# Row tiles of 64 + 64 tokens in a Perceiver block, with the expert FFN of the first tile issued inside the self-attention of the second

### What does this kernel compute?

```python
x = x + xattn(layernorm(x), ctx)      # x 256 x 256, ctx 4096 x 256, one head
x = x + self_attn(layernorm(x))       # groups of 64 tokens, 16 heads, causal, q and k rms-normed
x = x + ffn(x)                        # as below

def ffn(x):                           # 2 micro-batches of 128 tokens, 8 experts, 16 tokens each
    xa = layernorm(x) @ attn_w + attn_b + x
    g = xa.reshape(2, 8, 16, 256)                 # micro-batch, expert, token
    h = gelu(einsum("metd,edf->metf", g, w1) + b1)
    y = einsum("metf,efd->metd", h, w2) + b2      # w1 256 x 1024, w2 1024 x 256 per expert
    return gelu(y @ next_w + next_b)
```

### What does the change do?

A tile now holds 64 rows of either micro-batch, so tile 0 holds all tokens of experts 0 to 3. `x` is loaded, and each output tile stored, by two transfers of 64 partitions in place of one of 128. FFN group 0 is issued between the steps of tile 1's self-attention, in place of the `warm` matmuls, and its last layer (`finish(0)`) inside group 1. The orders on ScalarE and VectorE follow. The w2 of expert 0 takes the place of the w1 of expert 4 among the early loads. PSUM banks of the FFN are assigned anew.

```diff
+            tiled = x[0].rearrange("(m t r) d -> m r t d", m=MICRO, t=TT)
+            for m in range(MICRO):
+                sp.dma_start(x_sb[m * MR:(m + 1) * MR], tiled[m]).then_inc(ld_x, 16)
             sp.dma_start(wk_sb, halves(xWk)).then_inc(ld_wk, 16)
...
             for t in range(TT):
                 sp.wait_ge(out_ready, t + 1)
-                sp.dma_start(out[0, t * P:(t + 1) * P, :], xres[:, t, :]).then_inc(stored, 16)
-            sp.wait_ge(stored, 16 * TT)
+                for m in range(MICRO):
+                    at = m * P + t * MR
+                    sp.dma_start(out[0, at:at + MR, :], xres[m * MR:(m + 1) * MR, t, :]).then_inc(stored, 16)
+            sp.wait_ge(stored, 16 * TT * MICRO)
...
-                    last = transpose(xaT_bank[t][:, dc * P:(dc + 1) * P], rows[:, t, dc:D:DC])
+                    by_expert = xaT_bank[t][:, dc * P:(dc + 1) * P].rearrange("p (j m i) -> p m j i", m=MICRO, i=TPE)
+                    last = transpose(by_expert, rows[:, t, dc:D:DC])
                 last.then_inc(xaT_done, 1)
...
+            x_attn(0)
             turn_a(1, 0)
-            x_attn(0)
             turn_a(1, 1)
-            self_values(1, 0)
-            self_values(1, 1)
             turn_xa(0)
-            warm(bank[4], 3)
-            turn_yn(1)
-            warm(bank[4], 3)
-            project_y(1)
-            warm(bank[4], 3)
-            turn_x2(1)
-            warm(bank[4], 2)
-            x_attn(1)
-            warm(bank[4], 4)
-            turn_xa(1)
-
-
-            def first(g, h):
+
+            def first(g, h, dc):
                 n = g * FH + h
-                if n == 0:
-                    pe.wait_ge(xaT_ready, TT)
-                for dc in range(DC):
-                    for j in range(EG):
-                        e = g * EG + j
-                        if h == 0 and dc == 0:
-                            pe.wait_ge(ld_w1[e], 16)
-                        last = mm(f1_bank[n][j * QUAD:(j + 1) * QUAD, :], xaT[:, dc, e * QUAD:(e + 1) * QUAD],
-                                  w1_of(e)[:, dc * DFF + h * HALF:dc * DFF + (h + 1) * HALF],
-                                  start=(dc == 0), stop=(dc == DC - 1))
-                last.then_inc(f1_done, 1)
+                if h == 0 and dc == 0:
+                    pe.wait_ge(xaT_ready, g + 1)
...
+                for j in range(EG):
+                    e = g * EG + j
+                    if h == 0 and dc == 0:
+                        pe.wait_ge(ld_w1[e], 16)
+                    last = mm(f1_bank[n][j * QUAD:(j + 1) * QUAD, :], xaT[:, dc, e * QUAD:(e + 1) * QUAD],
+                              w1_of(e)[:, dc * DFF + h * HALF:dc * DFF + (h + 1) * HALF],
+                              start=(dc == 0), stop=(dc == DC - 1))
+                if dc == DC - 1:
+                    last.then_inc(f1_done, 1)
 
...
+            def finish(t):
+
+                pe.wait_ge(yT_ready, MICRO * (t + 1))
+                for c in range(DC):
+                    last = mm(fin_bank[t][:, 0:D], qT[:, t, c], nextw_sb[:, c], start=False, stop=(c == DC - 1))
+                last.then_inc(fin_done, 1)
+
+            self_values(1, 0)
+            self_values(1, 1)
+            first(0, 0, 0)
+            first(0, 0, 1)
+            turn_yn(1)
+            first(0, 1, 0)
+            project_y(1)
+            first(0, 1, 1)
             turn_h(0, 0)
-            first(1, 0)
+            turn_x2(1)
+            second(0, 0)
+            x_attn(1)
             turn_h(0, 1)
-            first(1, 1)
-            second(0, 0)
+            second(0, 1)
+            turn_xa(1)
+            turn_y(0)
+            next_bias(0)
+            first(1, 0, 0)
+            first(1, 0, 1)
+            finish(0)
+            first(1, 1, 0)
+            first(1, 1, 1)
             turn_h(1, 0)
-            second(0, 1)
+            second(1, 0)
             turn_h(1, 1)
-            second(1, 0)
-            turn_y(0)
             second(1, 1)
-            next_bias(0)
             turn_y(1)
             next_bias(1)
-            for t in range(TT):
-
-                pe.wait_ge(yT_ready, MICRO * (EGN - 1) + t + 1)
-                for c in range(DC):
-                    last = mm(fin_bank[t][:, 0:D], qT[:, t, c], nextw_sb[:, c], start=False, stop=(c == DC - 1))
-                last.then_inc(fin_done, 1)
+            finish(1)
 
 
...
             keep_q(1)
+            keep_x2(0)
             self_exp(1, 0)
-            keep_x2(0)
             self_exp(1, 1)
             keep_a(1, 0)
             keep_a(1, 1)
-            keep_yn(1)
-
             A(table_junk[:], warm_bf[:, 0:1], ACT.Gelu).then_inc(act_order, 1)
-            keep_x2(1)
-            for n in range(EGN * FH):
+
+            def gelu_h(n):
                 act.wait_ge(f1_biased, n + 1)
                 A(wide_a[:, n], wide_a[:, n], ACT.Gelu).then_inc(gelu_ready, 1)
-            for t in range(TT):
+
+            def gelu_out(t):
                 act.wait_ge(fin_done, t + 1)
                 A(rows[:, t], fin_bank[t][:, 0:D], ACT.Gelu).then_inc(fin_gelu, 1)
+
+            keep_yn(1)
+            gelu_h(0)
+            gelu_h(1)
+            keep_x2(1)
+            gelu_h(2)
+            gelu_out(0)
+            gelu_h(3)
+            gelu_out(1)
...
-                V.tensor_tensor(xaT[:].rearrange("p c (e m i) -> p c e m i", m=MICRO, i=TPE)[:, :, :, t],
-                                xaT_bank[t][:, 0:D].rearrange("p (c e i) -> p c e i", c=DC, i=TPE),
-                                attnb_sb[:].unsqueeze(2).unsqueeze(3).to_broadcast([P, DC, E, TPE]),
-                                ALU.add).then_inc(xaT_ready, 1)
+                V.tensor_tensor(xaT[:, :, t * P:(t + 1) * P],
+                                xaT_bank[t][:, 0:D].rearrange("p (c i) -> p c i", c=DC),
+                                attnb_sb[:].unsqueeze(2).to_broadcast([P, DC, P]), ALU.add).then_inc(xaT_ready, 1)
 
...
             add_self(0)
             shift_scores(1, 0)
+            norm_h0(0)
             shift_scores(1, 1)
-            norm_h0(0)
             keep_v(1)
             add_h0(0)
-            divide_y(1)
-            add_self(1)
             keep_xa(0)
-            norm_h0(1)
-            add_h0(1)
-            keep_xa(1)
 
 
...
-                    dst = qT[:, m].rearrange("p c (e i) -> p c e i", i=TPE)[:, :, g * EG:(g + 1) * EG]
+                    dst = qT[:, g].rearrange("p c (m e i) -> p c m e i", m=MICRO, i=TPE)[:, :, m]
                     src = yT_bank[g][:, 0:D].rearrange("p (c e m i) -> p c e m i", c=DC, m=MICRO, i=TPE)
...
+            def add_out(t):
+                dve.wait_ge(fin_gelu, t + 1)
+                V.tensor_tensor(xres[:, t], xres[:, t], rows[:, t], ALU.add).then_inc(out_ready, 1)
+
...
             dve.wait_ge(ld_late, 16 * N_LATE)
+            divide_y(1)
             bias1(0)
+            add_self(1)
             bias1(1)
             keep_h(0)
+            norm_h0(1)
+            add_h0(1)
+            keep_h(1)
+            keep_xa(1)
+            bias2(0)
+            keep_y(0)
             bias1(2)
-            keep_h(1)
             bias1(3)
             keep_h(2)
+            add_out(0)
             keep_h(3)
-            bias2(0)
-            keep_y(0)
             bias2(1)
             keep_y(1)
-            for t in range(TT):
-                dve.wait_ge(fin_gelu, t + 1)
```

More of the change, by code:

```diff
@@ L38, in perceiver_block @@
     EGN = E // EG
+    MR = P // MICRO
     HALF = 512
@@ L44, in perceiver_block @@
     RAW_RING, T_RING, P_RING = 3, 2, 3
-    W1_EARLY = 5
+    W1_EARLY = 4
     SLOT = DC * DFF
@@ L56, in perceiver_block @@
         w1_early = sbuf("w1_early", [P, W1_EARLY, SLOT])
+        w2_early = sbuf("w2_early", [P, SLOT])
         wv_sb = sbuf("wv_sb", [P, DC, D])
@@ L149, in perceiver_block @@
                   (over_cL[:, 3], 8), (over_scores1[:, 1], 8), (over_p[:, 0:SLOT], 8)]
-        W1_LATE = E - W1_EARLY
+        late_loads = [("w2", 1), ("w2", 2), ("w2", 3), ("w1", 4), ("w1", 5), ("w1", 6), ("w1", 7),
+                      ("w2", 4), ("w2", 5), ("w2", 6), ("w2", 7)]
         def w1_of(e):
-            return w1_early[:, e] if e < W1_EARLY else places[e - W1_EARLY][0]
+            return w1_early[:, e] if e < W1_EARLY else places[late_loads.index(("w1", e))][0]
         def w2_of(e):
-            return places[W1_LATE + e][0].rearrange("p (h b d) -> p h b d", h=FH, b=FB)
+            home = w2_early[:] if e == 0 else places[late_loads.index(("w2", e))][0]
+            return home.rearrange("p (h b d) -> p h b d", h=FH, b=FB)
         psum = whole.enter_context(nc.psum_tensor("psum", [P, 8, 512], F32))
@@ L174, in perceiver_block @@
         x2_bank, xa_bank, xaT_bank = [bank[5], bank[2]], [bank[4], bank[3]], [bank[5], bank[2]]
-        f1_bank = [bank[4], bank[7], bank[0], bank[1]]
-        hT_bank = [bank[2], bank[5], bank[4], bank[7]]
-        f2_bank, yT_bank, fin_bank = [bank[6], bank[3]], [bank[0], bank[1]], [bank[2], bank[5]]
```

(81 more changed lines are left out.)

### Where does the old version spend its time?

How to read it: one execution, slowest core, us unless ns; L and a number is a source line. 1 busy time by engine, 2 the same in 40 slices (tenths; PEclk the granted TensorE clock), 3 DMA queues, 4 the chain that set the end, 5 groups by cost and what they waited for, 6 DMA issues and landing times.

```text
span 139.6 us, 2621 instructions
## 1 busy us (share of the span) xinstructions
PE 126.0 (90%) x992; PEld 97.5 (70%) x994; DVE 89.2 (64%) x184; ACT 65.4 (47%) x133; POOL 50.5 (36%) x54
## 2 busy tenths in 40 slices
PE   6389999999878999999769999999989989999990
PEld 2078999899878857888568997986567542446460
DVE  1545557999999987999984624733496352633231
ACT  4026658875777318777762592343524511220011
POOL 6206872546642630788844484001330030000000
PEclk9969999999999999999986999999999999999999
DMA  3999997294891000000022899999999410000002
GB/s 65 307 353 386 337 403 297 90 401 137 282 371 80 0 5 0 0 0 0 27 102 103 221 216 348 410 406 408 408 408 406 187 47 5 0 0 0 5 0 75
DMA packets 8654, 25.46 MB, mean 182 GB/s; under 512 B 1602, under 2 KB 4035, under 8 KB 7619
## 3 DMA queue, kind: packets, MB, share of 16 engines
q1 hardware_dynamic: 8306, 25.04, 49.9%
q10 hardware_dynamic: 272, 0.26, 0.5%
q0 software_dynamic: 64, 0.00, 0.4%
HBM read 25.04 MB, written 0.26 MB: 181 GB/s over the span
## 4 chain that ended last, share of the span: by engine, by line
PE 54%; DVE 30%; issue 6%; ACT 4%; DMA 3%; POOL 1%; DVEq 0%
PE psum L388 11%; DVE scores L1063 9%; PE psum L535 8%; DVE xaT L1038 8%; PE psum L732 5%; PE psum L752 5%; DVE tL L987 3%; DMA x_sb<-in_x 3%; PE psum L393 3%; PE psum L567 3%; PE psum L556 2%; PE psum L630 2%; PE psum L422 2%; PE psum L473 2%; PE psum L470 2%
## 5 line engine op out<-in xcount | busy, mean ns | idle before, releaser
L320 POOL TENSOR_TENSOR cL<-raw_ctx,cH 128x1024 fp32r<-128x1024 f32 x8 | 17.5, 2189 | 19.1 <-ACT cH L811 19.1
L358 POOL TENSOR_TENSOR pL<-scores,pH 128x512 fp32r<-128x512 f32 x14 | 19.6, 1406 | 9.8 <-ACT pH L848 9.8
L1038 DVE TENSOR_TENSOR xaT<-xaT,scores 128x256 f32<-128x256 f32 x30 | 20.1, 728 | 2.5 <-ACT scores L827 2.5
L467 PE MATMUL psum<-gH,tH 128*128 128x256 f32 x64 | 18.9, 296 | 0.0
L470 PE MATMUL psum<-gH,tL 128*128 128x256 f32 x64 | 18.2, 284 | 0.6 <-DVE tL L987 0.6
L1063 DVE TENSOR_TENSOR scores<-scores,wide_a 128x512 f32<-128x512 f32 x16 | 18.3, 1175 | 0.1
L473 PE MATMUL psum<-gL,tH 128*128 128x256 f32 x64 | 18.3, 285 | 0.0
L313 POOL TENSOR_TENSOR root<-base,neg_half 128x1 f32<-128x1 f32 x12 | 6.7, 563 | 30.9 <-DVE base L1109 12.4
L827 ACT ACTIVATE scores<-psum 128x256 f32<-128x256 f32 x32 | 10.5, 385 | 8.9 <-PE psum L473 8.9
L535 PE MATMUL psum<-cH,pH 128*128 128x258 f32 x64 | 14.3, 306 | 0.3 <-ACT pH L848 0.3
L535 PE MATMUL psum<-cH,pL 128*128 128x258 f32 x64 | 14.1, 303 | 0.4 <-POOL pL L358 0.3
(11 more groups left out here) (157 smaller groups left out, 253.3 us busy)
## 6 DMA issues: line engine op xcount, KB each, us to landing
w_early<-in_L_ffn_w SPq DMA_DIRECT2D x5, 1024.0 KB, 7.1
raw_ctx<-in_ctx SPq DMA_DIRECT2D x8, 512.0 KB, 4.7
over_cH<-in_L_ffn_w SPq DMA_DIRECT2D x4, 1024.0 KB, 14.0
over_cL<-in_L_ffn_w SPq DMA_DIRECT2D x4, 1024.0 KB, 16.1
over_scores<-in_L_ffn_w SPq DMA_DIRECT2D x2, 1024.0 KB, 17.7
b_sb<-in_L_ffn_b SPq DMA_DIRECT2D x2, 512.0 KB
over_p<-in_L_ffn_w SPq DMA_DIRECT2D x1, 1024.0 KB, 19.7
wqkv_sb<-in_L_attn_w_qkv SPq DMA_DIRECT2D x1, 768.0 KB, 9.7
```

The costliest lines, as they stand in the source:

```text
L320: nc.gpsimd.tensor_tensor(cL[:, k], raw[:, k % RAW_RING], cH[:, k, :, 0:D].bitcast(F32), ALU.subtract).then_inc(cL_ready, 1)
L358: nc.gpsimd.tensor_tensor(pL[:, n % P_RING], scores[t][:, k], pH[:, n % P_RING].bitcast(F32), ALU.subtract).then_inc(pL_ready, 1)
L467: mm(dst, tH[:, k % T_RING, c, at], gH[:, c], start=(c == 0 and b == 2 * h), stop=False, skip_group_check=True)
L1038: V.tensor_tensor(top[:, t], top[:, t], blocks, ALU.max).then_inc(top_ready, 1)
```

### What were the times without the change?

| what | value |
| --- | --- |
| time, median of 3 runs | 140.83 us |
| span of the profiled execution | 139.6 us |
| TensorE busy with matmuls | 126.0 us (90%) |
| VectorE, ScalarE, GpSimd busy | 89.2, 65.4, 50.5 us |
| mean granted TensorE clock | 0.976 |
| TensorE's chain, end of `self_values(1, 1)` | 107.77 us |
| start of the FFN's first matmul | 114.92 us |
| end of the last matmul | 136.23 us |
| end of the last VectorE addition | 137.10 us |

### What was expected?

TensorE was taken to set the time from 107.8 to 136.2 us. 140.8 us plus 2.4 us against the change plus 0.4 us for transfers gave 143.6 us, stated as 143.2 us for overlap; range 141.0 to 145.0 us.

### Faster or slower?

New time over old: 1.0352, so slower.

The changed kernel takes 145.54 us, median of four runs (145.31 to 146.29), against 140.72 us for the kernel before: ratio 1.0352, 95% interval 1.0301 to 1.0402, that is 4.8 us slower. The prediction of 143.2 us had the side right and half the size of the loss; 145.54 us lies above its range.

The account below looks back on a forecast made before the run.

Parts of the forecast that it names:

- loss in the order: FFN and tile 1: 5.5 us of waits plus 0.5 us of delay, less 3.6 us gained, 2.4 us against the change.
- waits that would overlap: Whole kernel: some waits overlap better than stacked, so the sum of 143.6 us was stated as 143.2 us.
- the price of the transfers: Both ends: one more issue each, 0.44 us for x, half of 1.21 us for the last store; 0.4 us counted.
- smaller pieces land sooner: Load of x and last store: earlier landing offsets part of the extra issues, leaving 0.4 us in all.
- bare waits between the halves of the FFN: TensorE in both FFN groups, turn_y(0) and the end: waits that halves used to cover, together 5.5 us.
- tile 1's self-attention 0.5 us later: norm_h0(0) ahead of the scores and turn_xa(0) ahead of self_values delay tile 1 by some 0.5 us.
- removed fillers: TensorE fillers (L393), 8.8% of a 36 us view: their waits can be filled, gaining at most about 3.2 us.
- The strongest way to the other side: Copies arrive during pipelined matmuls; only two 0.8 us waits in group 1 and 0.4 us of transfers remain: 139.2 us; faster 0.13.

### Why was the prediction right about the side and wrong about the size?

**The main cause is that the transfers at both ends were cut in two, the load of x above all; the order of the FFN comes second.** With both transfers made whole again in the changed kernel the time fell from 145.54 to 141.81 us, so 3.7 of the 4.8 us went with them. Alone, in the kernel before, the cut load cost 2.9 us and the cut stores 1.3 us; the order cost 1.9 us by the traces. The forecast was 2.4 us of loss in the order and 0.4 us for the cut transfers, together 143.6 us, taken down to 143.2 us for waits that would overlap. The order cost less than that, and the transfers far more.

**The step that failed is the price of the transfers.** The forecast took one more issue for each end, 0.44 us for x and half of 1.21 us for the last store (a stretch that held a pause: the two issues in it took 0.36 us each), and then held that "smaller pieces land sooner, so I count 0.4 us in all". With the load cut alone the time was 143.72 us against 140.82 us, 2.9 us more (ratio 1.0214, 1.0123 to 1.0306). With the stores cut alone it was 142.08 us, 1.3 us more. What the runs showed in its place:

- The half-width pieces were not cheaper to issue but dearer: 1.44 us for the two loads where one took 0.44 us, and, with the stores alone cut, 0.57 to 0.60 us for a store of 64 KB where one of 128 KB took 0.36 us.
- The last of the smaller pieces did not land sooner, and the path waits for the last. With the stores alone cut, each of 64 KB landed after 2.0 us, where the last one of 128 KB took 1.7 us. Of the load, the first piece landed 3.3 to 3.6 us after its issue began, the whole transfer after 3.8 to 4.1 us, but the second piece took 4.6 to 7.5 us.
- The head of SyncE's queue is shared ground. Between 2 and 3 us the kernel before moved 82 packets of SyncE's queue, with x, and 5 of ScalarE's, with Wq; with the load cut it was 12 and 234, and in the two profiles of the changed kernel 62 and 251, 5 and 198. x was read at 6.34, 7.26, 7.69 and 9.12 us in the four profiled runs with this load, and at 4.74, 4.93 and 5.02 us in the three with one transfer. Wq ahead of x is only part of the reason: in all four, Wq was through by 4 us. In the three later ones SyncE's queue then moved 90 to 152 packets between 4 and 6 us, in the earliest one 307; what held it is not shown.
- The row maximum that everything waits for came 50.20 to 50.58 us after the start in the three runs with one transfer, and 51.38 to 53.97 us in the four. Two amounts make up each difference to the kernel before within 0.02 us: how much later x was read (1.41, 2.33, 2.76, 4.19 us) and how much longer the eight matmuls of the query projection took than the 2.25 us of the kernel before (-0.25, 0.36, 0.98, -0.42 us). In these seven runs the projection was the shorter the higher TensorE's granted clock was: 1.83 us at a mean of 0.98, 2.25 us at 0.79, 3.23 us at 0.55. From 8 or 9 us on the clock stood at 0.50, up to about 12 us in the three runs with one transfer and in the first profile of the changed kernel, and up to between 14 and 16 us in the three with a later x; whether the late x kept it low, no run separates. A load cut into two pieces of full width, with x read at 5.16 us, still cost 1.9 us: 0.76 us by the context behind it in the queue, 0.82 us in the projection.

The profile of the first comparison shows the mildest of these cases, 1.2 us. In it alone the two ends (1.18 and 0.81 us) and the order (1.93 us) weigh about the same. Of the 4.8 us timed there, 0.9 us are more than the two profiled spans differ by: 0.7 us because the profiled execution of the kernel before was longer than its timed ones (139.6 us against about 138.9 us), and 0.2 us because that of the changed kernel was the fastest of its four.

The Trainium skill, "DMA: Bandwidth & Descriptors", section "Issuing engines are not separate DMA queues", says that transfers "will ultimately run on the same 16 DMA engines and interleave with each other". The trace agrees: between 3 and 4 us in the kernel before SyncE's queue moved 157 packets and ScalarE's 148; with the load cut, 234 packets of Wq passed in the microsecond in which SyncE's queue moved 12. The same section says that issuing from several engines saves only the time on the sequencer, which is usually small beside the transfer; here the issue of a piece of 128 KB took 0.60 to 0.76 us and its landing 3.3 us or more, so the issue is indeed the smaller part, but the second piece was issued only behind the first, 0.8 us after the start.

**The waits were foreseen, and slightly too large.** The forecast stacked 5.5 us of bare waits between the halves of the FFN; the trace has six waits of 0.55 to 0.85 us, 4.5 us in all, where the kernel before has one of 0.5 us. It saw tile 1's self-attention 0.5 us later by the reordered steps; that stage grew by 0.72 us. Against this stood 3.2 us of removed fillers. The balance was forecast as 2.4 us and is 1.93 us. The terms as measured, 4.5 + 0.7 - 3.2 - 0.5, make only 1.5 us, so the balance came out a little closer than its terms, and 0.4 us of it is not traced. With whole transfers put back into the changed kernel, these stages keep the same surplus (1.92 us).

**Why early work did not pay.** A half of the FFN goes through TensorE, VectorE, ScalarE, TensorE, VectorE and TensorE again. TensorE runs in program order, and the kernel before put other matmuls between the steps of a half, and its TensorE waited for none of these steps. The change spent group 0's matmuls in the gaps of tile 1's self-attention, whose fillers were only 3.2 us, and left group 1 alone: nothing then stood between its `turn_h` and its `second`. Moving three pieces of group 0 (its transposed output, the bias row and its last layer) back between the steps of group 1, and one `second` behind a transpose, cut the waits to 1.5 us and the stage from 30.07 to 26.39 us; the kernel took 142.60 us, still with the cut transfers. Early issue is worth something if enough is held back to cover the tail: 2.47 us in this stage against the kernel before, or 1.75 us with the 0.72 us that tile 1's self-attention still loses.

**The strongest way to the other side** (waits that overlap with pipelined matmuls, 139.2 us) did not come: each of the four `second` waited 0.75 to 0.80 us for its copy.

### What carries over to other kernels?

When work is moved forward in an in-order queue, look at what it used to cover where it came from: keep enough independent matmuls between the steps of the last dependent chain. Do not price a transfer at the head of a kernel by its own issue time; ask which other queue's transfer passes it when it starts later, and what everything waits for. A layout that cuts the first load and the last store in two paid at both ends here, so weigh that before the layout's gain inside. And look at several executions before a stage is priced: the start of this kernel lost between 1.2 and 3.8 us by the same cut.

### What did the runs show of the hardware that was not expected?

**A clock that falls in some executions of the same stretch.** Between 72 and 80 us TensorE's granted clock fell to 0.50 in the profiled runs of the kernel before, of the changed kernel and of the kernel with the load cut, and stayed at 1.00 in the five others. Time per engine in two stretches of the kernel before (stretch, its length, busy time and count per engine, granted clock, share of DMA, GB/s):

```profile
core 0: us, PE busy (x) PEld busy (x) DVE busy (x) ACT busy (x) POOL busy (x), PEclk, DMA share, GB/s
68.00:72.00 4.00, 1.68 (x13) 1.27 (x12) 3.96 (x6) 2.71 (x5) 3.13 (x3) 1.00 0.22 76
72.00:76.00 4.00, 4.00 (x19) 3.65 (x19) 1.67 (x4) 1.20 (x3) 1.26 (x1) 0.57 0.30 107
```

and in the changed kernel with whole transfers:

```profile
68.00:72.00 4.00, 1.68 (x12) 1.27 (x11) 3.96 (x6) 2.71 (x5) 3.21 (x3) 1.00 0.22 87
72.00:76.00 4.00, 4.00 (x33) 3.88 (x32) 2.72 (x8) 2.47 (x6) 1.89 (x3) 1.00 0.38 91
```

In either, TensorE had been busy for 1.68 of the 4 us ahead. 0.50 is the level of 1.2 GHz, 1.00 that of 2.4 GHz. The two stages of cross-attention around it take 51.97 to 51.99 us with the fall and 50.36 to 50.41 us without: 1.6 us. It struck the profiled runs of both kernels, before and after, so it cancels there; it does not cancel in the medians, as the executions of the kernel before beside the experiments nearly all fall into some of 137.8 to 139.0 us at a mean clock of 0.987 or more and some of 139.2 us and above at 0.975 or 0.976, the mean clock of the profile with the fall. The Trainium skill, "TensorE: Matmul & The Clock Gate", section "Part 1: The HAM clock gate", has the gate follow how busy TensorE has recently been; the idle stretch ahead of the fall agrees, but the second kernel had the same one and kept its clock, and no run here shows what decides.

**Where a transfer lands is no constant.** The same load of x in two pieces was read 2.8 us apart in four runs (6.34 to 9.12 us).
